# Box sums of squares: channels before columns, and the final block's add on another engine

**Profiler page.** One profiled execution on the slowest core, in us unless ns is written; L12 is line 12 of the kernel. 1 busy time (PEld: TensorE's weight loads), 2 busy tenths in 40 slices (PEclk: granted clock), 3 DMA queues, 4 the chain that ended last, 5 costly groups with the idle time before them and its releaser, 6 DMA issues.

```text
span 798.2 us, 19210 instructions; the slowest of 8 cores (795.9 to 798.2 us)
## 1 busy us (share of the span) xinstructions
PE 730.6 (92%) x7786; PEld 630.7 (79%) x7786; DVE 698.7 (88%) x1220; ACT 542.3 (68%) x1105; POOL 191.0 (24%) x207
## 2 busy tenths in 40 slices
PE   0299898999999999999999999999989995999995
PEld 0155787888888888888888888888878885999995
DVE  4779799999999999999999999999994644598986
ACT  0243868677787878677777868777676651788884
POOL 2200311122221111112221111111231100356565
PEclk9999899999999999999999999999999997999998
DMA  8900000000000000000000000000000100011111
GB/s 263 280 12 2 1 2 2 1 21 2 22 21 2 21 2 21 2 22 2 21 4 19 21 2 22 1 21 2 21 14 9 41 22 10 26 55 61 60 58 62
DMA packets 18327, 25.06 MB, mean 31 GB/s; under 512 B 3136, under 2 KB 14784, under 8 KB 17856
## 3 DMA queue, kind: packets, MB, share of 16 engines
q1 hardware_dynamic: 18240, 23.84, 9.3%
HBM read 17.54 MB, written 6.29 MB: 30 GB/s over the span
## 4 chain that ended last, share of the span: by engine, by line
issue 44%; PE 30%; POOL 11%; DVE 9%; SPq 3%; ACT 2%; DMA 1%; DVEq 0%; POOLq 0%; ACTq 0%
PE turned L863 6%; POOL a_tri_lo L449 4%; POOL a_tri_hi L449 4%; DVE conv_out L1204 4%; PE ring L873 3%; PE y_sums L873 3%; PE proj L595 3%; PE proj L606 2%; PE proj L545 2%; POOL ln_rs L435 1%; PE proj L854 1%; SPq L382 1%; ACT conv_out L903 1%; PE proj L878 1%; SPq L378 1%
## 5 line engine op out<-in xcount | busy, mean ns | idle before, releaser
L1204 DVE SCALAR_TENSOR_TENSOR conv_out<-conv_in,w_conv,conv_out 128x512 f32<-128x512 f32 x336 | 237.7, 768 | 2.9 <-ACT conv_out L903 2.2
L449 POOL TENSOR_TENSOR a_tri_lo<-a_lo,upto_rel 128x768 fp32r<-128x768 f32 x32 | 47.1, 1473 | 420.0 <-DVE gate L1230 300.6
L606 PE MATMUL proj<-gate,w_out 128*128 128x256 f32 x540 | 121.8, 380 | 0.5 <-DVE xb L1255 0.2
L606 PEld LDWEIGHTS proj<-gate,w_out 128*128 128x128 f32 x540 | 101.1, 190 | 15.1 <-issue 1.6
L903 ACT ACT_TABLE_LOAD x66 | 84.7, 1283 | 2.4 <-PEq L1550 1.3
L903 ACT ACTIVATE gate<-proj 128x512 f32<-128x512 f32 x48 | 28.5, 594 | 66.3 <-PE proj L595 66.3
L903 ACT ACTIVATE y_affine<-turned,chan 128x128 f32<-128x128 f32 x192 | 70.2, 463 | 1.4 <-PE turned L615 1.4
L449 POOL TENSOR_TENSOR a_tri_hi<-a_hi,upto_rel 128x768 fp32r<-128x768 f32 x32 | 47.8, 1495 | 50.0 <-DVE conv_out L1219 47.5
L595 PE MATMUL proj<-xz_hi,w_z_hi 128*128 128x256 f32 x288 | 53.6, 294 | 6.2 <-issue 4.8
L903 ACT ACTIVATE x_d<-conv_out,d_chan 128x128 f32<-128x128 f32 x192 | 59.3, 391 | 0.0
L739 PEld LDWEIGHTS y_sums<-x_dt,mix 64*64 64x64 f32 x1536 | 47.3, 135 | 7.8 <-issue 5.0
(11 more groups left out here) (182 smaller groups left out, 1685.0 us busy)
## 6 DMA issues: line engine op xcount, KB each, us to landing
xb<-in_x SPq DMA_DIRECT2D x8, 768.0 KB, 12.8
out<-gate SPq DMA_DIRECT2D x32, 192.0 KB, 1.9
xres<-in_x SPq DMA_DIRECT2D x15, 384.0 KB, 3.5
gate<-in_w_xbc SPq DMA_DIRECT2D x1, 1152.0 KB, 9.2
conv_out<-in_w_z SPq DMA_DIRECT2D x1, 1152.0 KB, 7.0
w_out<-in_w_out SPq DMA_DIRECT2D x1, 1152.0 KB, 9.6
mix<-in_same_group SPq DMA_DIRECT2D x2, 192.0 KB, 7.6
conv_in<-in_x SPq DMA_DIRECT2D x1, 384.0 KB, 4.4
```

Source lines behind the costliest of these rows:

```text
L449: e.tensor_tensor(out.rearrange("p (h l) -> p h l", h=HEADS), a.unsqueeze(2).to_broadcast([P, HEADS, CK]), upto_rel[:].unsqueeze(1).to_bro ...
L606: mm = e.matmul(proj[1][:, n * HALF:(n + 1) * HALF], w_out[:, k, m * P:(m + 1) * P], gate[:, h, k], start=(k == 0), stop=(k == ZC - 1))
L1204: e.scalar_tensor_tensor(out=acc, in0=conv_in[:, c, dy:ROWS + dy, dx:dx + W], scalar=w_conv[:, c, tap:tap + 1], in1=acc, op0=ALU.mult, op1 ...
```

**Timings so far.**

| what | value |
|---|---|
| time, three runs | 799.66, 800.63, 854.3 us |
| profiled execution, its own time | 799.97 us |
| its span, slowest core | 798.2 us (cores 795.9 to 798.2) |
| PE busy in the span | 730.6 us (92%) |
| DVE, ACT, POOL busy | 698.7, 542.3, 191.0 us |
| PE busy from 685 to 780 us | 95.00 of 95 us, granted clock 1.00 |
| DVE, ACT busy from 700 to 720 us | 18.64, 16.20 of 20 us |
| ScalarE, 128x384 copy or square out of PSUM | 493 to 515 ns each, overlapping |
| VectorE, 128x384 reciprocal | about 2540 ns |

**Computes.**

```python
x = x + layer0(gn(x))            # projections, 3x3 convolution, scan, output projection
# layer 1; v = gn(x), shape (8, 64, 64, 384), float32
s     = box_sum(v, axis=2, w=5)                    # along image columns
num   = box_sum(s * s, axis=3, w=20)               # along channels
d     = box_sum(box_sum(v * v, 2, 5), 3, 20)
denum = d * norm[None, :, :, None]                 # norm: elements in each column window
x = x + num / denum
```

**Patch.** The squares of a tile are made by ScalarE in SBUF from `xg`, two instructions per tile, in slots 2 and 3 of the tile before. TensorE sums them over channels first (block's squares as the weights, `band_c` as the moving operand, which also turns the block), ScalarE copies the sum, and one product with `band_wn` as the weights and 384 columns gives the denominator. VectorE makes the last block's product and sum. `box_c_sq` takes the place of `sq_t` and `qw`; `sq` lies in buffers of layer 0.

```diff
+        sq = [w_out[:]...[:, 0:KC * TT]..., conv_in[:]...[:, 0:KC * TT]...]
...
             def l1_stage1(q, u, i):
-                e.wait_ge(l1_squared, START + q * 2)
+                e.wait_ge(l1_x_copied, START + q)
                 for k in range(KC):
                     mm = e.transpose(proj[0][:, k * P:(k + 1) * P], xg[u][:, k, i * P:(i + 1) * P], ident[:])
                 mm.then_inc(l1_transposed, 1)
+                e.wait_ge(l1_squared, q // SUBS * 2 + 1 + (i > 1 if q >= SUBS else q > 0))
+                e.wait_ge(l1_sq_copied, START + q)
+                for k in range(KC):
+                    mm = e.matmul(turned[:, 1, BAND_LO[k]:BAND_HI[k]], sq[u][:, k, i * P:(i + 1) * P],
+                                  band_c[:, k, 0:BAND_HI[k] - BAND_LO[k]], start=(k == 0), stop=(k == KC - 1), ...)
+                mm.then_inc(l1_sq_boxed, 1)

             def l1_stage2(q, i):
-                e.wait_ge(l1_squared, START + q * 2 + 2)
-                e.wait_ge(l1_box_w_read, START + q * 2)
-                for src, band, n in ((xg_t, band_w, 0), (sq_t, band_wn, 1)):
-                    for k in range(KC):
-                        mm = e.matmul(turned[:, n, k * P:(k + 1) * P], src[:, i % 2, k * P:(k + 1) * P], band, ...)
+                e.wait_ge(l1_x_copied, START + q + 1)
+                e.wait_ge(l1_box_w_read, START + q)
+                for k in range(KC):
+                    mm = e.matmul(turned[:, 0, k * P:(k + 1) * P], xg_t[:, i % 2, k * P:(k + 1) * P], band_w, ...)
                 mm.then_inc(l1_box_w, 1)
+                e.wait_ge(l1_sq_copied, START + q + 1)
+                e.wait_ge(l1_sums_copied, START + q - 1)
+                e.matmul(l1_sums(i)[:, 1, 0:C], band_wn, box_c_sq[:, i % 2], start=True, stop=True)

             def l1_stage3(q, i):
-                for src, n in ((qw, 1), (s2, 0)):
-                    for k in range(KC): ...      # band_c products of both
+                for k in range(KC): ...          # band_c products of s2 alone
...
+            def l1_squares(t, u, lo, hi):        # ScalarE
+                e.wait_ge(l1_x_ready, START + t + 1)
+                if t > 1:
+                    e.wait_ge(l1_sq_boxed, (t - 1) * SUBS)
+                act(sq[u][:, :, lo:hi], xg[u][:, :, lo:hi], ACT.Square).then_inc(l1_squared, 1)
+
+            def l1_copies(q, i):
                 e.wait_ge(l1_transposed, START + q + 1)
-                act(xg_t[:, i % 2], proj[0][:, 0:C], ACT.Copy).then_inc(l1_squared, 1)
-                act(sq_t[:, i % 2], proj[0][:, 0:C], ACT.Square).then_inc(l1_squared, 1)
+                act(xg_t[:, i % 2], proj[0][:, 0:C], ACT.Copy).then_inc(l1_x_copied, 1)
+                e.wait_ge(l1_sq_boxed, q + 1)
+                act(box_c_sq[:, i % 2], turned[:, 1, 0:C], ACT.Copy).then_inc(l1_sq_copied, 1)

             def l1_boxes(q, i):
                 e.wait_ge(l1_box_w, q + 1)
                 act(s2[:, i % 2], turned[:, 0, 0:C], ACT.Square).then_inc(l1_box_w_read, 1)
-                act(qw[:, i % 2], turned[:, 1, 0:C], ACT.Copy).then_inc(l1_box_w_read, 1)

             def l1_slot(t, u, i, stages=3, last=False):
                 q = t * SUBS + i
-                l1_squares(q, i)
+                if q == 0:
+                    l1_squares(0, 0, 0, P)
+                l1_copies(q, i)
+                if q == 0:
+                    l1_squares(0, 0, P, TT)
                 if stages > 1:
                     l1_boxes(q - 1, (i - 1) % SUBS)
                 if stages > 2:
                     l1_x1(q - 2, (i - 2) % SUBS)
+                if i > 1 and not last:
+                    l1_squares(t + 1, 1 - u, (i - 2) * HALF, (i - 1) * HALF)
...
                 if i == 1 and not last:          # VectorE
                     e.wait_ge(l1_transposed, START + t * SUBS)
+                    e.wait_ge(l1_squared, t * 2)
                     l1_norm(t + 1, 1 - u)
...
-            l1_ratio(end * SUBS - 1, SUBS - 1)
+            q, i = end * SUBS - 1, SUBS - 1
+            l1_ratio(q, i)
+            total = num_den[q % L1_BUFFERS][:, 0]
+            e.wait_ge(l1_reciprocal, q + 1)
+            e.tensor_tensor(total, total, rec[:, i % 2], ALU.mult).then_inc(l1_last_term, 1)
+            e.wait_ge(out_stored[i], START + (end - 1) * 16)
+            e.wait_ge(l1_last_term, 1)
+            e.tensor_tensor(out_b[:, i], total, x1_t[q % L1_BUFFERS], ALU.add).then_inc(l1_last_out, 1)
```

More of the change, by code:

```diff
@@ L251, in carve @@
             return conv_out_flat[:, n * 2 * C:(n + 1) * 2 * C].rearrange("p (n c) -> p n c", n=2)
-        xg_t, sq_t, s2, qw, x1_pair, rec = (carve(n) for n in range(6))
+        xg_t, s2, box_c_sq, x1_pair, rec = (carve(n) for n in range(5))
+        sq = [w_out[:].rearrange("p k c -> p (k c)")[:, 0:KC * TT].rearrange("p (k n) -> p k n", k=KC),
+              conv_in[:].rearrange("p c r w -> p (c r w)")[:, 0:KC * TT].rearrange("p (k n) -> p k n", k=KC)]
         num_den = [carve(7), y[:].rearrange("p (n c) -> p n c", n=2),
@@ L351, in build @@
         l1_transposed = sem("l1_transposed")
+        l1_x_copied = sem("l1_x_copied")
         l1_squared = sem("l1_squared")
+        l1_sq_boxed = sem("l1_sq_boxed")
+        l1_sq_copied = sem("l1_sq_copied")
         l1_box_w = sem("l1_box_w")
@@ L360, in build @@
         l1_out = sem("l1_out")
+        l1_last_term = sem("l1_last_term")
+        l1_last_out = sem("l1_last_out")
         conv_first_tap = sem("conv_first_tap")
@@ L407, in _ @@
                 for i in range(SUBS):
-                    e.wait_ge(l1_out, START + t * SUBS + i + 1)
+                    if t * SUBS + i + 1 < NSUB:
+                        e.wait_ge(l1_out, START + t * SUBS + i + 1)
+                    else:
+                        e.wait_ge(l1_last_out, 1)
                     e.dma_start(A["out"][t, i * P:(i + 1) * P], out_b[:, i]).then_inc(out_stored[i], 16)
@@ L507, in _ @@
             end = TILES
-            for i in (SUBS - 2, SUBS - 1):
-                l1_add((end - 1) * SUBS + i, end - 1, i)
+            l1_add(end * SUBS - 2, end - 1, SUBS - 2)
         @block.tensor
@@ L855, in l1_stage1 @@
                 mm.then_inc(l1_transposed, 1)
-            def l1_stage2(q, i):
-                e.wait_ge(l1_squared, START + q * 2 + 2)
-                e.wait_ge(l1_box_w_read, START + q * 2)
-                for src, band, n in ((xg_t, band_w, 0), (sq_t, band_wn, 1)):
-                    for k in range(KC):
-                        mm = e.matmul(turned[:, n, k * P:(k + 1) * P], src[:, i % 2, k * P:(k + 1) * P], band,
-                                      start=True, stop=True)
+                e.wait_ge(l1_squared, q // SUBS * 2 + 1 + (i > 1 if q >= SUBS else q > 0))
@@ new lines, in l1_stage1 @@
+                e.wait_ge(l1_sq_copied, START + q)
+                for k in range(KC):
+                    mm = e.matmul(turned[:, 1, BAND_LO[k]:BAND_HI[k]], sq[u][:, k, i * P:(i + 1) * P],
+                                  band_c[:, k, 0:BAND_HI[k] - BAND_LO[k]], start=(k == 0), stop=(k == KC - 1),
+                                  skip_group_check=True)
+                mm.then_inc(l1_sq_boxed, 1)
+            def l1_stage2(q, i):
+                e.wait_ge(l1_x_copied, START + q + 1)
+                e.wait_ge(l1_box_w_read, START + q)
+                for k in range(KC):
+                    mm = e.matmul(turned[:, 0, k * P:(k + 1) * P], xg_t[:, i % 2, k * P:(k + 1) * P], band_w, start=True, stop=True)
@@ L865, in l1_stage2 @@
                 mm.then_inc(l1_box_w, 1)
+                e.wait_ge(l1_sq_copied, START + q + 1)
+                e.wait_ge(l1_sums_copied, START + q - 1)
+                e.matmul(l1_sums(i)[:, 1, 0:C], band_wn, box_c_sq[:, i % 2], start=True, stop=True)
             def l1_stage3(q, i):
-                e.wait_ge(l1_box_w_read, START + q * 2 + 2)
-                e.wait_ge(l1_sums_copied, START + q - 1)
-                for src, n in ((qw, 1), (s2, 0)):
[L872 to L875, removed]
+                e.wait_ge(l1_box_w_read, START + q + 1)
@@ L876, in l1_stage3 @@
+                for k in range(KC):
+                    mm = e.matmul(l1_sums(i)[:, 0, BAND_LO[k]:BAND_HI[k]], s2[:, i % 2, k * P:(k + 1) * P],
+                                  band_c[:, k, 0:BAND_HI[k] - BAND_LO[k]], start=(k == 0), stop=(k == KC - 1),
+                                  skip_group_check=True)
                 e.wait_ge(l1_sums_copied, START + q)
@@ L898, in _ @@
         def _(e):
-            for counted in (y_normed, bc_stored, xbc_stored, z_stored, y_scaled, l1_squared, l1_box_w_read, l1_sums_copied):
+            for counted in (y_normed, bc_stored, xbc_stored, z_stored, y_scaled, l1_x_copied, l1_sq_copied, l1_box_w_read, l1_sums_copied):
                 e.sem_inc(counted, START)
@@ L1132, in _ @@
             e.wait_ge(tiny_set, 1)
-            def l1_squares(q, i):
+            def l1_squares(t, u, lo, hi):
[4 more added lines that the diff above has]
+            def l1_copies(q, i):
```

(5 more changed lines are left out.)

**Forecast.** The prediction took TensorE, without idle time in a pipeline of 32 blocks of 3.44 us, to bound the kernel: 800.6 + 11.7 (waits) + 1 (start) - 1 (end) = 812, with some delay absorbed 811 us, range 803 to 816.

**Effect.** The kernel now needs 1.2% more time.

| | before | after |
|---|---|---|
| median, us | 800.51 | 810.1 (808.79 to 810.5) |
| ratio to before | 1 | 1.0119, 95% interval 1.0107 to 1.0132 |
| span of the profiled execution, us | 798.2 | 807.0 |

The account below looks back on a forecast made before the run.

Parts of the forecast that it names:

- ScalarE waits for the normalised tile in every tile anew: Slots 2 and 3: ScalarE's squares wait for normalisation; TensorE waits 1.3 us for its copy, 0.4 us for sums, about 1.7 per tile.
- In seven tiles, 11.7 us.: Block pipeline: TensorE's wait of about 1.7 us per tile recurs in seven tiles, adding 11.7 us.
- TensorE gains nothing from the wide product: Each block: two instructions of 384 columns take 0.68 us, replacing six of 128 that take 0.67 us.
- A side remark: Squares' work on TensorE: two thirds of it keeps its shape and only moves to another place.
- About 1 us lost at the start to the first tile's squares.: At the start the first tile's squares delay TensorE by about 1 us.
- About 1 us saved at the end: At the end two VectorE operations of about 0.56 us replace two GpSimd ones of 0.99, saving about 1 us with handover.
- The other side, 795 us: Strongest way to a faster kernel: wide pair costs 0.35 us, each block saves 0.3, 10 us in all, giving 795 us.
- With some of the delay absorbed, 811 instead of 812.: Final sum: some of the added delay is absorbed, lowering the forecast from 812 to 811 us.

**Why the prediction was right, and where its terms were off.**

The main cause: ScalarE runs its program in order, and the change put an instruction into it that waits for VectorE's normalisation of the next tile. The copy that frees TensorE's PSUM buffer stands behind it. TensorE, which bounds this part and had no idle time in it, now stands 1.58 us in each of six tiles, 9.5 us together. With the tile normalised one slot earlier, all else kept, the kernel took 800.01 us (ratio to before 0.9996, interval 0.9986 to 1.0006) instead of 810.1; with the squares taken from the tile before normalisation, so that they need no wait, it took 799.82. The earlier normalisation alone, in the kernel before, changed nothing (800.61 us). The Trainium skill, page Perfetto Trace Analysis, section Tensor Engine Instruction, says that ScalarE, VectorE and GpSimd keep strictly first-in first-out order in their execution queues; the trace agrees: the copy out of PSUM, whose own input had long been there, started only when a square that had waited 1.85 us was nearly done.

The prediction, 811 us (803 to 816), held the measured 810.1. Step by step:

- *ScalarE waits for the normalised tile in every tile anew, and TensorE stands for its late copies, 1.3 us at the next transposes and 0.4 us at the wide product (the denominator's one product of 384 columns).* The mechanism was right and both parts showed, in every tile from the third on: 1.36 us (in one tile the transposes started at 733.84 us of the span instead of 732.48) and 0.2 us (the wide product stood 1.93 us behind the transposes, without a wait 1.72). The second part was put at twice its size.
- *In seven tiles, 11.7 us.* Wrong: six. At the start VectorE has nothing else to do and normalises the second tile right behind the first (1.37 us later in the trace), so ScalarE's first squares for it find it ready. The waits measured 6 x 1.58 = 9.5 us. From the transposes of the first tile's last block to the last block's column products the changed kernel took 108.43 us, and with the earlier normalisation 99.06, which makes them 9.4. The product was also slightly off: seven times 1.7 is 11.9.
- *TensorE gains nothing from the wide product: two instructions of 384 columns take 0.68 us, six of 128 take 0.67.* Nearly: the two take 0.64 us. That is 0.03 us per slot, and over the same stretch, 29 slots, 0.7 us (99.06 against 99.76 before). With the wide product split into three of 128 columns again, the slots measured 3.44 to 3.45 us against 3.41, and the kernel's time could not be told from the other's. The estimate scaled up a mean of 0.226 us for 256 columns. The Trainium skill, page Perfetto Trace Analysis, section Matmuls, says that larger matmuls are more efficient where they can be had; this trace agrees in direction, and the size here is those 0.03 of 0.67 us, since the columns stay the same. A side remark was misread: of a block's twelve instructions for the squares six keep their shape, which is half and not two thirds. No term used it.
- *About 1 us lost at the start to the first tile's squares.* It was 1.4. In the trace TensorE stands 0.99 us before the second block's channel sums, for squares that come from one instruction of 1.15 us over the other three blocks. No run shows how much of the 1.4 us this wait makes.
- *About 1 us saved at the end, where two operations of VectorE take the place of two of GpSimd.* The exchange was right: VectorE's operations took 0.56 us each, and the way from the last reciprocal to the end of the sum shrank from 2.19 to 1.25 us. The end as a whole, from the last block's column products, saved only 0.7 us (11.90 to 11.24), as its part before that reciprocal's end grew by 0.3. TensorE's wide product waits there 0.79 us for ScalarE, a wait that the forecast had no term for; that it makes those 0.3 us was not tested.
- *The other side, 795 us, if the wide product cost 0.35 us.* It cost 0.64. Even without the wait the changed kernel is only level with the one before (0.9996): in its trace the 0.7 us of the columns and the 0.7 us at the end are spent on 1.6 us at the start. No run changed the start or the end alone.
- *With some of the delay absorbed, 811 instead of 812.* No row stood behind this step, and no absorption shows: all six waits cost the same.

That 811 came so near to 810.1 is in part luck. The wait was put 2.3 us too high and the columns' gain 0.7 too low, which together made the forecast 3.0 us too long. The start was put 0.4 us too low and the saving at the end 0.3 too high, which took back 0.7. The 1 us called absorbed, without a reason, took back another.

**What to carry to other kernels.**

Before work is moved to an engine that has spare time, look at what the moved instruction waits for and at what stands behind it in that engine's program: that ScalarE was busy only 16.20 of 20 us did not help here, where one wait of 1.85 us in order cost the bounding engine 1.58 us. When a tile comes just in time for one consumer, a new consumer that wants it a slot earlier needs the producer moved as well; here one digit in VectorE's loop gave the 9.8 us back. A product with the same columns in fewer instructions saved only a small part of its time here, 0.03 of 0.67 us.

**What the runs showed of the hardware.**

One small price: at granted clock 1.00 a 4-byte product of 384 columns took 0.64 us for its two instructions, 0.32 each, against 0.112 for one of 128 columns: 0.336 us for the same columns in three, so about 0.008 us saved for each instruction left out. Gaps of TensorE of 1.1 us, by the modelled ends of matmuls, every 15.2 us left the granted clock at 1.00 from 711 to 784 us.
